# Work reordered on all engines of a gated-recurrence and channel-mix kernel, with the out projection ahead of the next convolution

### What is the reference?

```python
def _L0_attn_ref(x, ...):
    x_conv = _causal_depthwise_conv(x, conv_weight, conv_bias)      # 4 taps
    r_t = sigmoid(x_conv @ Wr_w.T + Wr_b)
    i_t = sigmoid(x_conv @ Wi_w.T + Wi_b)
    a_t = power(sigmoid(log_a), 8.0 * r_t)
    b_t = sqrt(clip(1.0 - a_t * a_t, 1e-06)) * (i_t * x_conv)
    h = _parallel_scan(a_t, b_t)      # with log A clipped at -80
    return _rmsnorm(h @ out_w.T, norm_w)
def _L0_ffn_ref(x, W_r, W_k, W_v, mu_r, mu_k):
    x_prev = x shifted by one token
    r = sigmoid((mu_r * x + (1 - mu_r) * x_prev) @ W_r.T)
    k = (mu_k * x + (1 - mu_k) * x_prev) @ W_k.T
    return r * (square(relu(k)) @ W_v.T)
x = x + _layernorm(_L0_attn_ref(_layernorm(x), ...))
x = x + _layernorm(_L0_ffn_ref(_layernorm(x), ...))      # (8, 4096, 1024)
```

### Which lines change?

PE runs the out projection of chunk c-1 right behind gate i of chunk c, and then the convolution of c+1, whose banks the eviction of that out projection frees; before, the convolution came first. ScalarE splits each chunk's exponentials in halves, with the out evictions among them and the convolution's evictions behind them. VectorE multiplies gate i by the convolution earlier, moves the third norm, `shift_diff(0)` and `mix_k(0)` ahead at the last chunk of the mixer, and in the second layer interleaves `evict_v` with `add_x2`. The load of `ow` is issued behind the transposes of chunk 1, and the first norm's steps stand between the weight loads. In the second layer stores of y stand behind the next transposes in the queue, `ln4` of the present chunk stands ahead of `ln3` on POOL, relu(c, 2) and the norm of c-1 stand ahead of two squares, and the squares of x2 and of v alternate on ScalarE; of these only the stores are shown. At the last chunk of the mixer the square root writes `dq`, behind all exponentials, as in the other chunks.

```diff
@@ -240,17 +240,16 @@
             transpose_t3(1)
             store_o(LAST)
             load_q(3)
-            for c in range(NCH + 1):
-                for d, s in ((c - 1, 2), (c - 1, 3), (c, 0), (c, 1)):
-                    if s == 2 and 1 <= c < LAST:
-                        transpose_t3(c + 1)
-                    if s == 0 and 1 <= c and c + 3 < NCH:
-                        load_q(c + 3)
-                    if 0 <= d < NCH:
-                        on.wait_ge("y", SUB * d + s + 1)
-                        sp.dma_start(rows(y_h, d, s), vout[:, s, :]).then_inc(S["sty%d" % s], 16)
-                        if d + 3 < NCH:
-                            load_X(d + 3, s)
+            for c in range(1, NCH + 1):
+                if c < LAST:
+                    transpose_t3(c + 1)
+                for s in range(SUB):
+                    on.wait_ge("y", SUB * (c - 1) + s + 1)
+                    sp.dma_start(rows(y_h, c - 1, s), vout[:, s, :]).then_inc(S["sty%d" % s], 16)
+                    if c + 2 < NCH:
+                        load_X(c + 2, s)
+                if c + 3 < NCH:
+                    load_q(c + 3)
             for s in range(SUB):
                 on.wait_ge("sty%d" % s, 16 * NCH)
...
             weight("wr", "w_wr0", 0, 512)
+            on.wait_ge("g_set", 2)
+            ln1_rstd(0, 0)
             weight("wr", "w_wr1", 512, D)
+            ln1_rstd(0, 1)
             weight("wi", "w_wi0", 0, 512)
             weight("wi", "w_wi1", 512, D)
-            weight("ow", "w_ow")
-            on.wait_ge("g_set", 2)
-            ln1_rstd(0)
-            ln1_rstd(1)
             for c in range(NCH):
+                if c == 0:
+                    ln1_rstd(1, 0)
+                    ln1_rstd(1, 1)
                 if c + 1 < NCH:
                     halo(c + 1)
+                if c == 0:
+                    on.wait_ge("tr13", 16)
+                    weight("ow", "w_ow")
                 if c + 2 < NCH:
-                    ln1_rstd(c + 2)
...
@@ -466,27 +471,25 @@
                 on.wait_ge("xc", 8 * (c + 1))
                 for m in range(KC):
                     on.wait_ge("w_wr%d" % (m // 4), 16)
-                    if c >= 2:
-                        on.wait_ge("oe", SUB * (c - 2) + m // 2 + 1)
                     gate(c, "wr", "pr", m)
                 for m in range(KC):
                     on.wait_ge("w_wi%d" % (m // 4), 16)
                     on.wait_ge("sgr", 8 * c + m + 1)
                     gate(c, "wi", "pi", m)
+                if c >= 1:
+                    on.wait_ge("w_ow", 16)
+                    on.wait_ge("hb", 2 * c)
+                    for j in range(8):
+                        on.wait_ge("sgi", 8 * c + j + 1)
+                        token_group(hb, ow, "po", j)
                 if c < LAST:
                     transposed("tr1", c + 1)
                     for m in range(KC):
-                        on.wait_ge("sgi", 8 * c + m + 1)
+                        if c >= 1:
+                            on.wait_ge("oe", SUB * (c - 1) + m // 2 + 1)
+                        else:
+                            on.wait_ge("sgi", m + 1)
                         conv(m)
-                if c >= 1:
-                    on.wait_ge("w_ow", 16)
-                    on.wait_ge("hb", 2 * c)
-                    for j in range(8):
-                        if c < LAST:
-                            on.wait_ge("xc", 8 * (c + 1) + j + 1)
...
                 on.wait_ge("mn", 2 * c + hf + 1)
+                on.wait_ge("eg", 8 * (c + 1))
                 fs = slice(4 * hf, 4 * hf + 4)
-                if c < LAST:
-                    on.wait_ge("eg", 8 * (c + 1))
-                a.activation(dq[:, fs, :] if c < LAST else ub[:, fs, 1:CH + 1], ub[:, fs, 1:CH + 1],
-                             AF.Sqrt, bias=1.0, scale=-1.0).then_inc(S["sqrt"], 1)
+                a.activation(dq[:, fs, :], ub[:, fs, 1:CH + 1], AF.Sqrt, bias=1.0, scale=-1.0
+                             ).then_inc(S["sqrt"], 1)
...
-                if c < LAST:
+                    if m == 3 and c == 0:
+                        for n in range(4):
+                            exp_s(0, n)
+                        for n in range(4):
+                            exp_g(0, n)
+                if c == 0:
+                    for m in range(KC):
+                        evict_xc(1, m)
+                    for m in range(4, KC):
+                        exp_s(0, m)
+                    for m in range(4, KC):
+                        exp_g(0, m)
+                elif c < LAST:
+                    for m in range(4):
+                        exp_s(c, m)
+                    evict_o(c - 1, 0)
+                    for m in range(4):
+                        exp_g(c, m)
+                    evict_o(c - 1, 1)
+                    evict_o(c - 1, 2)
+                    for m in range(4, KC):
+                        exp_s(c, m)
+                    evict_o(c - 1, 3)
                     for m in range(KC):
                         evict_xc(c + 1, m)
-                        if c >= 1:
-                            exp_s(c, m)
-                    if c == 0:
-                        for m in range(KC):
-                            exp_s(0, m)
-                    for s in range(SUB):
-                        if c == LAST - 1:
+                    if c == LAST - 1:
+                        for s in range(SUB):
                             square_x2(0, s)
-                        exp_g(c, 2 * s)
-                        exp_g(c, 2 * s + 1)
-                        if c >= 1:
-                            evict_o(c - 1, s)
+                    for m in range(4, KC):
+                        exp_g(c, m)
                 else:
-                    for m in range(KC):
+                    square_o(1, 0)
+                    square_o(1, 1)
+                    evict_o(c - 1, 0)
+                    square_o(1, 2)
+                    square_o(1, 3)
+                    for m in range(4):
                         exp_s(c, m)
-                    evict_o(c - 1, 0)
+                    evict_o(c - 1, 1)
+                    for m in range(4):
+                        exp_g(c, m)
+                    evict_o(c - 1, 2)
+                    evict_o(c - 1, 3)
+                    for m in range(4, KC):
+                        exp_s(c, m)
+                    for m in range(4, KC):
+                        exp_g(c, m)
                     for hf in range(2):
                         sqrt(c, hf)
-                    evict_o(c - 1, 1)
-                    for m in range(KC):
-                        exp_g(c, m)
-                        if m == 3:
...
-                    for s in range(SUB):
-                        evict_o(LAST, s)
-                        square_o(2, s)
-                    for s in range(SUB):
-                        square_q(2, s)
-                        sig_f(0, s)
+                    evict_o(LAST, 0)
+                    evict_o(LAST, 1)
+                    evict_o(LAST, 2)
+                    square_x2(1, 0)
+                    square_x2(1, 1)
+                    evict_o(LAST, 3)
+                    square_x2(1, 2)
+                    square_x2(1, 3)
+                    square_o(2, 0)
+                    sig_f(0, 0)
...
@@ -969,24 +1006,28 @@
             for c in range(NCH):
                 if c >= 1:
+                    if c == LAST:
+                        for s in range(SUB):
+                            norm3(0, s)
                     for hf in range(2):
                         mul_u(c - 1, hf)
                     for m in range(KC):
                         scan_h(c - 1, m)
                     carry_h(c - 1)
                     if c == LAST:
-                        for s in range(SUB):
-                            norm3(0, s)
+                        shift_diff(0)
                 for m in range(KC):
                     scan_r(c, m)
                     if m == 3:
                         steps(c, 0)
                         carry_r(c, 0)
+                        mul_t(c, 0)
                     if m == 6:
-                        mul_t(c, 0)
+                        mul_t(c, 1)
+                if c == LAST:
+                    mix_k(0)
                 steps(c, 1)
                 carry_r(c, 1)
-                mul_t(c, 1)
                 if c + 2 < NCH:
                     for s in range(SUB):
                         ln1_stats(c + 2, s)
@@ -1000,10 +1041,7 @@
                 if c + 2 < NCH:
                     for s in range(SUB):
                         ln1_norm(c + 2, s)
-                elif c == LAST:
-                    shift_diff(0)
                 min_s(c, 1)
-            mix_k(0)
             for hf in range(2):
                 mul_u(LAST, hf)
             for m in range(KC):
...
                         norm3(1, s)
                     for s in range(SUB):
                         mul_q(2, s)
-                    for s in range(SUB):
-                        add_x2(2, s)
```

(169 more changed lines are left out.)

### What did one profiled run look like?

How to read it: one execution, slowest core, us unless ns; L and a number is a source line. 1 busy time by engine, 2 the same in 40 slices (tenths; PEclk the granted TensorE clock), 3 DMA queues, 4 the chain that set the end, 5 groups by cost and what they waited for, 6 DMA issues and landing times.

```text
span 853.4 us, 11934 instructions; the slowest of 8 cores (846.4 to 853.4 us)
## 1 busy us (share of the span) xinstructions
PE 745.9 (87%) x3456; PEld 337.4 (40%) x3456; DVE 631.6 (74%) x920; ACT 565.4 (66%) x792; POOL 205.5 (24%) x429
## 2 busy tenths in 40 slices
PE   4887789989899998989855887998989899999994
PEld 4532334434344443434322333343434344444441
DVE  4673796997969999693979837886868787876624
ACT  5535769587894978769747673757475665845434
POOL 3000001010010101200100204727454554634404
PEclk7998999999999999999987989999999999999998
DMA  7995605319080170804892892546365574705112
GB/s 156 214 175 124 148 1 197 51 29 307 10 233 15 13 235 0 247 0 138 163 186 64 250 285 99 149 131 203 112 199 146 179 168 147 199 1 148 50 51 98
DMA packets 94704, 113.53 MB, mean 133 GB/s; under 512 B 65840, under 2 KB 69936, under 8 KB 94640
## 3 DMA queue, kind: packets, MB, share of 16 engines
q1 hardware_dynamic: 86304, 100.20, 40.9%
q0 software_dynamic: 8336, 12.58, 9.7%
HBM read 76.06 MB, written 33.55 MB: 128 GB/s over the span
## 4 chain that ended last, share of the span: by engine, by line
PE 25%; DVE 22%; issue 19%; ACT 11%; POOL 11%; DMA 6%; SPq 5%; DVEq 1%; POOLq 0%; ACTq 0%
PE PS L414 16%; DVE gb L832 8%; PE PS L396 4%; POOL tmp L267 4%; ACT junk L535 4%; PE PS L500 3%; POOL rs L267 3%; SPq L181 2%; DMA ln1F<-ln 2%; SPq L191 2%; DMA xin<-x 2%; POOL tmp L278 2%; DVE r L786 2%; DVE dq L800 2%; DVE ln L875 2%
## 5 line engine op out<-in xcount | busy, mean ns | idle before, releaser
L500 PE MATMUL PS<-xc,w_a 128*128 128x512 bf16 x512 | 114.9, 386 | 34.5 <-DVE xc L884 19.2
L414 PE MATMUL PS<-w_c,hb 128*128 128x512 bf16 x512 | 112.7, 379 | 18.7 <-ACT xc L558 16.0
L396 PE MATMUL PS<-xc,w_b 128*128 128x512 bf16 x512 | 113.7, 383 | 8.0 <-ACT r L543 5.7
L396 PE MATMUL PS<-xc,w_a 128*128 128x512 bf16 x512 | 111.8, 379 | 2.1 <-ACT xc L558 2.1
L500 PEld LDWEIGHTS PS<-xc,w_a 128*128 128x128 bf16 x512 | 50.3, 99 | 98.9 <-issue 42.1
L792 DVE TENSOR_TENSOR_SCAN ub<-r,ub,lcol 128x512 f32<-128x512 bf16 x64 | 82.2, 1284 | 7.2 <-DVE r L786 1.2
L414 PEld LDWEIGHTS PS<-w_c,hb 128*128 128x128 bf16 x512 | 49.1, 98 | 82.4 <-issue 25.2
L278 POOL TENSOR_SCALAR tmp<-mv 128x2 f32<-128x2 f32 x16 | 7.2, 451 | 302.4 <-DVE mv L770 302.3
L396 PEld LDWEIGHTS PS<-xc,w_b 128*128 128x128 bf16 x512 | 50.3, 99 | 70.5 <-issue 11.9
L832 DVE TENSOR_TENSOR_SCAN gb<-gb,hcar,tb 128x512 f32<-128x512 f32 x64 | 76.0, 1258 | 0.0
L396 PEld LDWEIGHTS PS<-xc,w_a 128*128 128x128 bf16 x512 | 50.0, 98 | 62.7 <-issue 2.8
(11 more groups left out here) (116 smaller groups left out, 1225.1 us busy)
## 6 DMA issues: line engine op xcount, KB each, us to landing
xin<-x SPq DMA_DIRECT2D x44, 512.0 KB, 6.2
y<-ob SPq DMA_DIRECT2D x8, 2048.0 KB, 8.9
qt<-y SPq DMA_DIRECT2D x32, 512.0 KB, 5.3
y<-ob SPq DMA_DIRECT2D x32, 512.0 KB, 2.9
ub<-x SPq DMA_DIRECT2D x12, 512.0 KB, 4.7
gb<-x SPq DMA_DIRECT2D x8, 512.0 KB, 6.8
w_a<-wr POOLq DMA_DIRECT2D x2, 1024.0 KB, 20.0
w_b<-wi POOLq DMA_DIRECT2D x2, 1024.0 KB, 39.0
```

The costliest lines, as they stand in the source:

```text
L396: mm = pe.matmul(bank(m), wsb[name][:, k, m * 128:(m + 1) * 128], xc[:, k, :], start=(k == 0), stop=(k == KC - 1))
L414: mm = pe.matmul(bank(j), act[:, k, s * 128:(s + 1) * 128], rhs(k)[:, half * 512:(half + 1) * 512], start=(k == 0), stop=(k == KC - 1))
L500: mm = pe.matmul(bank(m), wsb["fk"][:, k, m * 128:(m + 1) * 128], xk[:, k, :], start=(k == 0), stop=(k == KC - 1))
```

### How fast was the old version?

| | us |
|---|---|
| median of 3 runs | 857.11 |
| lowest and highest run | 855.88, 941.81 |
| the profiled execution's own time | 854.95 |
| its span (slowest core; the 8 cores 846.4 to 853.4) | 853.4 |
| PE, DVE, ACT, POOL busy | 745.9, 631.6, 565.4, 205.5 |
| PE busy in 51 us of the mixer (287 to 338) | 48.55 |
| PE busy in the 60 us from 440 to 500, where the layers meet | 36.11 |
| PE busy in the 250 us of the second layer from 500 to 750 | 228.99 |

### What happened to the run time?

Run time went down by 3.5%.

The changed kernel took 826.38 us (median of 4 runs, 825.51 to 889.44), the kernel before 856.57 beside it. The ratio is 0.9647, with a 95% interval of 0.9625 to 0.9669: faster by 3.5%, 30 us. The run of 889.44 us, in which the cores of one die ran at a lower granted clock (0.88 to 0.91), is left out of the ratio. Predicted were 829 us, 812 to 850.

A forecast was written before the change was run, and what follows sets the result against it. PE was taken to bound the kernel nearly everywhere, 745.9 of 853.4 us busy, so only its waits could be won back. Gains of 4 + 8 + 5 + 11 = 28 us take 857 to 829 us, range 812 to 850.

The forecast's parts named there:

- Start of the mixer: At the start, PE's transpose wait goes and half of chunk 0's exponentials run earlier: 8 us gained together.
- The mechanism named first: At the start, PE's 6.1 us wait for a transpose sharing the DMA with weight loads goes with `ow` moved away.
- Mixer's chunks: In the mixer, the out projection's 16.0 us wait goes, gate r newly waits for convolution evictions: net gain 4 us.
- the further 6 us for squares ahead of those evictions in three chunks: In mixer chunks 3, 5 and 6, squares ahead of the convolution's evictions on ScalarE cost some 6 us more.
- Meeting of the layers: Where the layers meet, the third norm comes some 12 us earlier, shortening PE's 19.2 us `mix_k` wait: net gain 5 us.
- the prediction's strongest way to a slower time: Third norm's transposes meet second-layer weight loads, last out projection 10 us later, uncovered evictions 3 us per chunk: about 865 us.
- The part that it foresaw as lost again: Before the last out projection, `shift_diff(0)` ahead of the last scans and late square roots partly lose `mix_k`'s gain; no size given.
- Second layer: In the second layer, interleaving with `add_x2` cuts PE's 15.3 us wait for `evict_v` to perhaps 4: gain 11 us.

### Why was the prediction right in its sum and wrong in its parts?

The prediction summed four stretches to a gain of 28 us, and 30 were measured. Three terms were too small, one had the wrong sign, and the errors cancelled: that the sum came out within 3 us is luck. The main cause of the measured gain is that waits of PE went in three places, worth 14.6 us by gate r of chunk 2, 8.7 in the next five chunks of the mixer, and 15.0 up to the first product k. From there on 9 us were given back.

**Start of the mixer: 8 us predicted, 14.6 measured.** The mechanism named first was right: the load of `ow` stood in the way of the transposes of chunk 1. With that load alone put back ahead of them, PE waited 6.62 us for a transpose again and the kernel was 9 us slower. It is not the larger part of the 14.6, though: on the median core that kernel was 4.9 us behind at gate r of chunk 2. The term left out that the first norm's steps now stand between the weight loads. By the starts of PE's work the lead was 2.5 us at the first transposition (13.87 us, not 16.40), 9.1 at the convolution of chunk 1, 12.8 at gate i of chunk 1 and 14.6 at gate r of chunk 2. What the norm's steps and the earlier exponentials win of it was not tried apart. The early product with gate i takes 4.3 us away here: with it put back late, chunk 1 to chunk 2 took 50.4 us in place of 54.7, and the kernel was 6 us faster by the ratio, 4 by the medians.

**Mixer's chunks: 4 us predicted, 8.7 measured.** The prediction said that the out projection would no longer wait for the convolution's evictions, and that gate r would wait some 0.9 us for them. Gate r waits 0.93 us in five chunks of seven. The step that failed was the further 6 us for squares ahead of those evictions in three chunks: chunks 3 and 5, which have them, take 49.46 us like the others, and so does chunk 6, whose squares stand behind the evictions. PE's order, with ScalarE's list that goes with it, is the cause: with the product with gate i late, a chunk still takes 49.46 us. With the convolution first and the product early it takes 50.0, before 51.2; so the early product would have won two thirds of it without the order.

**Meeting of the layers: 5 us predicted, 12.9 measured, up to product k of chunk 1.** The prediction had the third norm about 12 us earlier and left open whether its transposes would still meet the load of the second layer's weights. They don't: against that load they came 17.2 us earlier, from 10.8 behind its start to 6.4 ahead of it, and take 5.36 us to issue in place of 27.68. PE's wait for the first product k fell from 19.19 to 5.90 us, the larger part of the 15.0, and it is the part most easily lost. With the convolution put first again, and ScalarE's old list with it, the third norm came 2.4 us later and the load 0.9 us earlier. Then the transposes took 22.32 us, `shift_diff(0)` held VectorE for 25.73, product k waited 31.11, and the kernel took 855.5 us, as before the change. With the squares for that norm in one block again, and the convolution still first, it took 831.2; but there the load had moved as well, 7.7 us later, so which of the two starts decides is not shown apart. This was the prediction's strongest way to a slower time, and it lay about 3 us away. The part that it foresaw as lost again is there: the last out projection waits 10.06 us for `hb`, 1.69 before, and its 64 matmuls take 16.43 us in place of 13.97. Which of the two moves it named for that, `shift_diff(0)` ahead of the last scans or the square roots behind all exponentials, costs it was not tried.

**Second layer: a gain of 11 us predicted, a loss of 6.8 measured, from product k of chunk 1 to that of chunk 7.** The prediction's reason was that VectorE's evictions of v, interleaved with `add_x2`, would hold PE less, and PE's wait for `evict_v` did fall from 15.3 to 3.7 us. What the prediction put at nothing was ScalarE's list: two squares moved between the norm of the chunk before and the last relu. That norm waits for GpSimd (2.62 us in chunk 3), the squares add 2.1 us, and PE's wait for relu rose from 7.4 to 20.5 us. With these two squares alone put back, the kernel took 815.2 us, 9.5 less. With all lists of the second layer put back, the relu's included, it took 826.2; so the rest of the new lists together wins 11.0 us, the size that was predicted for the interleaving alone, and the moved squares spend it. The interleaving was not tried by itself.

A wait costs more than its length where TensorE's clock falls behind it. The stretches of the changed kernel around one wait for the last relu (columns: length, busy us and instructions of PE, its weight loads, VectorE, ScalarE and GpSimd, granted clock, DMA share, GB/s):

```profile
517.30:520.80 3.50, 3.50 (x16) 1.44 (x16) 0.25 (x1) 1.05 (x1) 1.62 (x6) 1.00 0.92 234
521.00:524.00 3.00, 0.00 (x0) 0.00 (x0) 0.00 (x0) 3.00 (x6) 0.00 (x0) 1.00 1.02 381
524.20:529.40 5.20, 5.20 (x17) 2.01 (x17) 5.02 (x6) 4.58 (x7) 2.73 (x4) 0.67 0.63 225
```

At a granted clock of 1.00 (2.4 GHz) 16 matmuls took 3.61 us; behind 3.23 us without work, with a mean of 0.67 in the stretch, 16 took 5.30; so it was behind four of the five waits for the last relu (4.89 us in one of them). Behind the fifth, of 2.97 us, 16 took 3.61, so the loss does not come each time. The Trainium skill (TensorE: Matmul & The Clock Gate, Part 1) says that a gate sets the array's clock by how busy it has recently been, 1.2 GHz when idle and 2.4 GHz when busy; the trace agrees, with a mean of 0.67 in the stretch behind the wait, between the 0.5 and the 1.0 that these two levels make. Behind the waits of 1.89 us ahead of product k in the kernel before, its 64 matmuls took 13.97 us, as without a wait.

### What carries over to other kernels?

Where several lists are reordered at once, cost every move on every engine against the wait that it feeds, not only the move that the change is about: two squares of 1.04 us each ahead of a relu took back 9.5 us of an 11 us gain. Work that waits on a DMA can be moved ahead of other work in an engine's list only if that DMA is done early: measure whether the whole transfer has been issued when the next large load starts. Here transposes whose issue ended 1.06 us ahead of a weight load held nobody, and with 3.2 us from their start to the load 31 us were lost. And try the parts alone: of these parts two, the early product and the order of the relus, were better undone; the two undone together were not run.

### What did the runs show of the hardware that was not expected?

Four transposes took 5.36 us to issue when the weight load came 6.4 us behind their start, 22.32 when it came 3.2 us behind, and 27.68 when it had begun 10.8 us ahead. With the convolution first and the squares ahead they took 9.8 to 10.0 us; why stays open. There their reader waited only on the one core of eight whose load began well before the issue ended (2.35 us before it, a wait of 12.58 us; at most 0.8 us before it on the others, none).

Two cores of the changed kernel's profile ran their second layer in part at a granted clock of 0.81, where a product of 64 matmuls took 16.98 us in place of 13.98, and yet ended within 0.5 us of core 0: on one of them PE was busy for all of the 168 us from 444 to 612, and on core 0 PE stood idle for 14.7 us of them. So the slower matmuls filled time in which PE waits on other cores.
